# O three slots behind the scores, and nine more probability tiles turned by blocks, in a two-layer graph attention kernel

## The edit

O of items 12 to 47 is computed in slot k+3 instead of k+2. Of these, the items with k % 4 == 1 are turned by blocks as well, which are nine. pt_hi, pt_lo, v, prob, x_bias, p_mid and p_bounce get one more buffer each, row_inv two more. For the late items ScalarE takes pt_hi of the block-turned ones ahead of normalise, and the second DMA step is issued a slot later. The last two of the late items' y are no longer kept in PSUM.

```diff
+    LATE = range(12, 48)
-    IN_PLACE = range(0, 57)
+    IN_PLACE = [k for k in range(0, 57) if k not in (LATE.stop - 2, LATE.stop - 1)]
...
-    BY_BLOCKS = [k for k in range(8, 58) if k % 2 == 0]
+    BY_BLOCKS = [k for k in range(8, 58) if k % 2 == 0 or k in LATE and k % 4 == 1]
...
     def turn_slot(j):
 
+        if j in LATE:
+            return j + 3
         return j + 2 if j < EXTRA else j + 1
...
-        p_mid = [w_in[1, "WvT"], w_in[1, "Wo"]]
+        p_mid = [w_in[1, "WvT"], w_in[1, "Wo"], sb("p_mid2", [P, LC, L])]
...
-        v_hi = [sb(f"v_hi{i}", [P, LC, D], F32R) for i in range(3)]
-        v_lo = [sb(f"v_lo{i}", [P, LC, D], F32R) for i in range(3)]
-        prob = [sb(f"prob{i}", [P, LC, L]) for i in range(2)]
-        pt_hi = sb("pt_hi", [P, LC, L], F32R)
-        pt_lo = sb("pt_lo", [P, LC, L], F32R)
-        x_bias = [sb(f"x_bias{i}", [P, LC, D]) for i in range(4)]
+        v_hi = [sb(f"v_hi{i}", [P, LC, D], F32R) for i in range(4)]
+        v_lo = [sb(f"v_lo{i}", [P, LC, D], F32R) for i in range(4)]
+        prob = [sb(f"prob{i}", [P, LC, L]) for i in range(3)]
+        pt_hi = [sb(f"pt_hi{i}", [P, LC, L], F32R) for i in range(2)]
+        pt_lo = [sb(f"pt_lo{i}", [P, LC, L], F32R) for i in range(2)]
+        x_bias = [sb(f"x_bias{i}", [P, LC, D]) for i in range(5)]
...
-        row_inv = [sb(f"row_inv{i}", [P, LC]) for i in range(2)]
+        row_inv = [sb(f"row_inv{i}", [P, LC]) for i in range(4)]
...
+            def read_prob(r):
+
+                sp.wait_ge(p_bounced[r % 3], (r // 3 + 1) * DMA)
+                for b in range(QUADS):
+                    sp.dma_start(quads(p_mid[r % 3])[b * QUAD:(b + 1) * QUAD], p_bounce_out[r % 3][b]
+                                 ).then_inc(p_loaded[r % 3], DMA)
...
+                if by_blocks(item(k - 1)) and k - 1 in LATE:
+                    read_prob(rank(item(k - 1)))
                 if by_blocks(it):
                     r = rank(it)
                     sp.wait_ge(p_blocks_done, r + 1)
-                    if r >= 2:
-                        sp.wait_ge(p_lo_done, r - 1)
-                    sp.dma_start(p_bounce_in[r % 2], p_blocks[:]).then_inc(p_bounced[r % 2], DMA)
+                    if r >= 3:
+                        sp.wait_ge(p_lo_done, r - 2)
+                    sp.dma_start(p_bounce_in[r % 3], p_blocks[:]).then_inc(p_bounced[r % 3], DMA)
...
-                if by_blocks(it):
-                    r = rank(it)
-                    sp.wait_ge(p_bounced[r % 2], (r // 2 + 1) * DMA)
-                    for b in range(QUADS):
-                        sp.dma_start(quads(p_mid[r % 2])[b * QUAD:(b + 1) * QUAD], p_bounce_out[r % 2][b]
-                                     ).then_inc(p_loaded[r % 2], DMA)
+                if by_blocks(it) and k not in LATE:
+                    read_prob(rank(it))
...
                 if by_blocks(it):
-                    act.wait_ge(p_loaded[rank(it) % 2], (rank(it) // 2 + 1) * DMA * QUADS)
-                    wait_items(act, o_psum, it, lag=1)
-                    nc.scalar.activation(by_block(pt_hi), of_blocks_2(p_mid[rank(it) % 2]),
+                    act.wait_ge(p_loaded[rank(it) % 3], (rank(it) // 3 + 1) * DMA * QUADS)
+                    wait_items(act, o_psum, it, lag=2)
+                    nc.scalar.activation(by_block(pt_hi[it.n2]), of_blocks_2(p_mid[rank(it) % 3]),
                                          ACT.Copy).then_inc(pt_hi_done, 1)
...
                 for old in turned(k):
-                    if k == old.n + 2 and not by_blocks(old):
+                    if k >= old.n + 2 and (old.n in LATE or not by_blocks(old)):
                         high_half_of_pt(old)
                 for old in normal_early(k):
                     if old.n < EXTRA - 1:
                         normalise(old)
                 for old in turned(k):
-                    if by_blocks(old):
+                    if by_blocks(old) and old.n not in LATE:
                         high_half_of_pt(old)
...
-                wait_items(pool, y_done, it, lag=4)
+                wait_items(pool, y_done, it, lag=5)
```

More of the change, by code:

```diff
@@ L44, with __init__ @@
 class Item:
-    def __init__(self, layer, n, b, n2, n3, n4, n8, b2, b4, b6, round, mask, out_due):
+    def __init__(self, layer, n, b, n2, n3, n4, n5, n8, b2, b4, b6, round, mask, out_due):
         self.layer, self.n, self.b = layer, n, b
-        self.n2, self.n3, self.n4, self.n8 = n2, n3, n4, n8
+        self.n2, self.n3, self.n4, self.n5, self.n8 = n2, n3, n4, n5, n8
         self.b2, self.b4, self.b6, self.round = b2, b4, b6, round
@@ L90, in item @@
         return Item(layer, n=k, b=b, n2=k % 2, n8=k % 8, b4=b % 4,
-                    n3=k % 3, n4=k % 4, b2=b % 2, b6=b % 6, round=b // 4, mask=b % 8, out_due=b // 2 * DMA)
+                    n3=k % 3, n4=k % 4, n5=k % 5, b2=b % 2, b6=b % 6, round=b // 4, mask=b % 8, out_due=b // 2 * DMA)
     def wait_items(eng, sem, it, lag=0):
@@ L158, in by_blocks @@
     def by_blocks(it):
-        return it.n in BY_BLOCKS
+        return it is not None and it.n in BY_BLOCKS
     def rank(it):
@@ L238, in in_dram @@
                     for i in range(count)]
-        bounce, p_bounce = in_dram("bounce", 4), in_dram("p_bounce", 2)
+        bounce, p_bounce = in_dram("bounce", 4), in_dram("p_bounce", 3)
         bounce_in, p_bounce_in = ([t.rearrange("a i b e -> (a i) b e") for t in u] for u in (bounce, p_bounce))
@@ L291, in gnn_two_layers @@
         blocks_done = sem("blocks_done")
-        p_bounced = [sem(f"p_bounced{i}") for i in range(2)]
-        p_loaded = [sem(f"p_loaded{i}") for i in range(2)]
+        p_bounced = [sem(f"p_bounced{i}") for i in range(3)]
+        p_loaded = [sem(f"p_loaded{i}") for i in range(3)]
         p_blocks_done, p_lo_done = sem("p_blocks_done"), sem("p_lo_done")
@@ L337, in pt_of @@
         def pt_of(it):
-            return (extra_pt_hi, extra_pt_lo) if it.n == EXTRA else (pt_hi, pt_lo)
+            return (extra_pt_hi, extra_pt_lo) if it.n == EXTRA else (pt_hi[it.n2], pt_lo[it.n2])
         def pt_bank(it):
@@ L510, in transpose_last @@
                     last = nc.tensor.transpose(last_pt[c][:, f, c * P:(c + 1) * P],
-                                               prob[LAST % 2][:, c, f * P:(f + 1) * P],
+                                               prob[LAST % 3][:, c, f * P:(f + 1) * P],
                                                ident[:])
@@ L629, in turn @@
                     pe.wait_ge(pt_lo_done, TURNS[it.n] - 1)
-                transpose4(pt_bank(it), prob[it.n2]).then_inc(pt_psum, 1)
+                transpose4(pt_bank(it), prob[it.n3]).then_inc(pt_psum, 1)
             def o_bank_free(it):
@@ L653, in average @@
                 o_bank_free(it)
-                product(o_bank(it.n), *pt_of(it), v_hi[it.n3], v_lo[it.n3]).then_inc(o_psum, 1)
+                product(o_bank(it.n), *pt_of(it), v_hi[it.n4], v_lo[it.n4]).then_inc(o_psum, 1)
             def average_beside_last(it):
@@ L659, in average_beside_last @@
                 wait_items(pe, y_done, it, lag=1)
-                half_product(o_bank(it.n)[:, 0, :], 0, pt_hi, pt_lo, v_hi[it.n3], v_lo[it.n3])
+                half_product(o_bank(it.n)[:, 0, :], 0, *pt_of(it), v_hi[it.n4], v_lo[it.n4])
                 transpose_last(0)
-                half_product(o_bank(it.n)[:, 1, :], 1, pt_hi, pt_lo, v_hi[it.n3], v_lo[it.n3]).then_inc(o_psum, 1)
+                half_product(o_bank(it.n)[:, 1, :], 1, *pt_of(it), v_hi[it.n4], v_lo[it.n4]).then_inc(o_psum, 1)
                 transpose_last(1)
@@ L667, in slot @@
                 for old in turned(k):
-                    if k == old.n + 2 and not by_blocks(old):
+                    if k >= old.n + 2 and not by_blocks(old):
                         turn(old)
@@ L699, in _ @@
                 pe.wait_ge(pt_lo_done, TURNS[LAST - 1] + 1 + c)
-                half_product(last_o[c], c, last_pt_hi, last_pt_lo, v_hi[end.n3], v_lo[end.n3]).then_inc(o_psum, 1)
+                half_product(last_o[c], c, last_pt_hi, last_pt_lo, v_hi[end.n4], v_lo[end.n4]).then_inc(o_psum, 1)
         @block.scalar
@@ L812, in slot @@
                     wait_items(act, s_masked[c], it)
-                    last = nc.scalar.activation(prob[it.n2][:, c, :], ps_sv[it.n2][:, c, 0, :], ACT.Exp, scale=-1.0,
+                    last = nc.scalar.activation(prob[it.n3][:, c, :], ps_sv[it.n2][:, c, 0, :], ACT.Exp, scale=-1.0,
                                                 bias=neg_max[it.n2][:, c:c + 1],
@@ L819, in slot @@
                         high_half_of_last(0)
-                    last = nc.scalar.activation(v_hi[it.n3][:, c, :], ps_sv[it.n2][:, c, 1, :], ACT.Copy)
+                    last = nc.scalar.activation(v_hi[it.n4][:, c, :], ps_sv[it.n2][:, c, 1, :], ACT.Copy)
                     if k == EXTRA + 1 and c == 0:
@@ L921, in invert @@
                 wait_items(dve, prob_done, it)
-                nc.vector.reciprocal(row_inv[it.n2][:], row_sum[it.n2][:]).then_inc(inv_done, 1)
```

(23 more changed lines are left out.)

## The program it belongs to

```python
def layer(x, adj, Wq, Wk, Wv, Wo, bo, gamma, beta):     # x: 32 x 256 x 256
    Q, K, V = x @ Wq, x @ Wk, x @ Wv
    sc = jnp.einsum('bld,bmd->blm', Q, K) / 16
    mask = adj == 0
    sc = jnp.where(mask, -jnp.inf, sc)
    sc = jnp.where(jnp.all(mask, axis=-1, keepdims=True), 0.0, sc)
    w = jax.nn.softmax(sc, axis=-1)
    out = jnp.einsum('blm,bmd->bld', w, V)
    y = x + out @ Wo + bo
    return layer_norm(y, gamma, beta)
```

## Where the time went without the edit

| what | value |
|---|---|
| time, median of 3 runs | 399.83 us (399.42 to 400.78) |
| the profiled execution's own time | 399.27 us |
| its span | 397.5 us |
| PE (matmuls) busy | 386.2 us, 97% |
| DVE (VectorE) busy | 342.4 us, 86% |
| POOL (GpSimd) busy | 320.0 us, 80% |
| ACT (ScalarE) busy | 318.7 us, 80% |
| DMA queue, share of 16 engines | 53.5%, 66.35 MB |
| granted TensorE clock | 0.995 of full |

### One profiled run, no edit

One profiled execution on the slowest core, in us unless ns is written; L12 is line 12 of the kernel. 1 busy time (PEld: TensorE's weight loads), 2 busy tenths in 40 slices (PEclk: granted clock), 3 DMA queues, 4 the chain that ended last, 5 costly groups with the idle time before them and its releaser, 6 DMA issues. The chain is left out here.

```text
span 397.5 us, 8347 instructions
## 1 busy us (share of the span) xinstructions
PE 386.2 (97%) x2206; PEld 337.8 (85%) x2206; DVE 342.4 (86%) x1230; ACT 318.7 (80%) x963; POOL 320.0 (80%) x286
## 2 busy tenths in 40 slices
PE   7999999999999999999999999999999999999992
PEld 6998998888888888888888888888888888888881
DVE  1578999998998979889898988899898889968997
ACT  3467788878788887978888887889888888968693
POOL 1556678988899888989889898989989898967662
PEclk9999999999999999999999999999999999999997
DMA  7990434876565746646565664657466353422122
GB/s 243 311 326 21 136 102 134 265 211 202 178 205 157 226 152 197 209 128 199 173 212 160 202 222 115 201 170 232 133 193 207 114 155 123 141 79 82 54 80 80
DMA packets 78975, 66.88 MB, mean 168 GB/s; under 512 B 6864, under 2 KB 71632, under 8 KB 78928
## 3 DMA queue, kind: packets, MB, share of 16 engines
q1 hardware_dynamic: 78928, 66.35, 53.5%
HBM read 42.99 MB, written 23.33 MB: 167 GB/s over the span
## 5 line engine op out<-in xcount | busy, mean ns | idle before, releaser
L813 ACT ACTIVATE prob<-ps_sv,neg_max 128x256 f32<-128x256 f32 x128 | 60.7, 474 | 51.9 <-DVE neg_max L928 51.8
L615 PE MATMUL ps_sv<-hc_hi,xt_lo 128*128 128x512 f32 x252 | 98.8, 392 | 0.0
L615 PE MATMUL ps_sv<-hc_lo,xt_hi 128*128 128x512 f32 x252 | 98.1, 389 | 0.0
L615 PE MATMUL ps_sv<-hc_hi,xt_hi 128*128 128x512 f32 x252 | 98.1, 389 | 0.0
L1140 POOL TENSOR_TENSOR rstd<-var_eps,minus_half 128x2 f32<-128x2 f32 x64 | 45.2, 706 | 31.5 <-DVE var_eps L894 31.4
L928 DVE CUSTOM_DVE_ANT_0 ps_sv<-ps_sv,mask 128x256 f32<-128x256 f32 x128 | 54.5, 427 | 18.1 <-PE ps_sv L615 17.5
L1096 POOL TENSOR_TENSOR xt_lo<-xt_in,xt_hi 128x512 fp32r<-128x512 f32 x31 | 40.3, 1301 | 23.5 <-ACT xt_hi L734 23.5
L772 ACT ACTIVATE normal<-centred,rstd 128x256 f32<-128x256 f32 x124 | 56.1, 508 | 0.7 <-issue 0.5
L615 PEld LDWEIGHTS ps_sv<-hc_hi,xt_hi 128*128 128x128 f32 x252 | 47.3, 188 | 10.0
L615 PEld LDWEIGHTS ps_sv<-hc_hi,xt_lo 128*128 128x128 f32 x252 | 47.4, 188 | 9.6
L615 PEld LDWEIGHTS ps_sv<-hc_lo,xt_hi 128*128 128x128 f32 x252 | 47.4, 188 | 9.6
(11 more groups left out here) (166 smaller groups left out, 1126.5 us busy)
## 6 DMA issues: line engine op xcount, KB each, us to landing
xt_in<-in_x_t_dram SPq DMA_DIRECT2D x32, 256.0 KB, 3.8
adj_in<-in_adj_dram SPq DMA_DIRECT2D x32, 256.0 KB, 4.1
x_in<-in_x_dram SPq DMA_DIRECT2D x32, 256.0 KB, 3.4
bounce<-blocks SPq DMA_DIRECT2D x32, 256.0 KB, 3.4
xt_mid<-bounce SPq DMA_DIRECT2D x128, 64.0 KB, 2.1
out_dram<-x_out SPq DMA_DIRECT2D x30, 256.0 KB, 2.7
p_bounce<-p_blocks SPq DMA_DIRECT2D x25, 256.0 KB, 2.1
w_WvT<-p_bounce SPq DMA_DIRECT2D x52, 64.0 KB, 2.0
```

Of the source, the lines that this page charges most:

```text
L615: last = nc.tensor.matmul(ps_sv[it.n2][:, c, :, :], u[:, f, rows], h_and_c(w, k, f), start=(i == 0), stop=(i == len(terms) - 1))
L813: last = nc.scalar.activation(prob[it.n2][:, c, :], ps_sv[it.n2][:, c, 0, :], ACT.Exp, scale=-1.0, bias=neg_max[it.n2][:, c:c + 1], accum_ ...
```

## On the chip

The edit cost 1.1% of the run time.

The changed kernel takes 404.35 us (404.15 to 404.70) beside 400.30 us for the kernel before in the same runs: 1.0106 times as long, 95% interval 1.0092 to 1.0119. The forecast was 396.4 us. The profiled execution has a span of 402.9 us, 5.4 us more than before.

A forecast was written before the change was run, and what follows sets the result against it. TensorE was taken to bound the kernel between items 12 and 50. From 399.8 us, 4.0 us saved on nine turns and 0.6 us added for waits and edge slots gave 396.4 us, range 395.0 to 399.4.

The forecast's parts named there:

- TensorE sets the pace, a turn costs it 0.44 us, nine are 3.96 us: Items 12 to 50: TensorE, busy all 40 us from 200 to 240, bounds the kernel; removing nine turns saves 3.96 us.
- VectorE comes out about even: For each of nine items, VectorE swaps a subtraction for a block turn, so its load stays about the same.
- GpSimd's 22.33 us fit into 22.52 us, with short waits before O of 0.3 to 0.5 us in all: Per four items GpSimd's work rises from 21.03 to 22.33 us in 22.52; short waits before O total 0.3 to 0.5 us.
- The third slot of delay before O gives time and costs nothing but its edges: The third slot gives the DMAs and pt_hi time; pt_lo keeps its place within a GpSimd slot; edges cost about 0.2 us.
- Slots 14 (no O) and 50 (two) cost 0.2 us: At the edges of the delayed range, slot 14 without an O and slot 50 with two cost another 0.2 us or so.
- The way to the other side: O waits for pt_lo in 27 slots, ending near 402 us: Three heavy GpSimd slots fall behind; O waits about 0.5 us in 27 slots, half or more absorbed; chance of slower 0.11.

## Afterwards

### Why the prediction was wrong

The change computes O, the product of the probabilities with the values, a slot later for 36 items, and turns nine more items' probabilities by blocks through HBM instead of by TensorE. The forecast was a gain of 3.4 us; measured was a loss of 4.05 us (404.35 against 400.30).

**The main cause** is VectorE's mask operation, which the diff does not touch. With the change it is issued in the middle of a GpSimd operation and waits for it: the operation takes 1.37 us on average in slots 16 to 47, where it took 0.44 (a slot handles the scores of one of the 64 items). With only this operation put in a form that also writes a row sum and stays at 0.67 us (the mask then has other values, so it is a measurement and not a mend), the changed kernel took 397.01 us (0.9915 of the kernel before, 0.9887 to 0.9942), 7.3 us less than the 404.35. The same edit gave the kernel before nothing (399.83 against 400.0). The wait reaches TensorE at the start of O, by way of GpSimd's pt_lo (the low half of the turned probabilities): there four items lose 0.82 us.

The Trainium skill bears on it: SBUF — State Buffer, section "Who interferes with whom", says that a tensor_scalar in a two-port mode and a GpSimd instruction exclude one another for a whole instruction, and that the form which also writes its accumulator is not among those. The trace agrees on both: 1.27 and 1.54 us for masks that ended 0.28 us after the GpSimd operation, and 0.645 to 0.677 us for all 32 with the accumulator. That the mask ran in a two-port mode is not shown by a row; it is inferred from these waits.

By steps:

- *TensorE sets the pace, a turn costs it 0.44 us, nine are 3.96 us.* Right in size. With the mask in the other form, four items take 22.60 us with the nine turns by blocks and 23.04 us without them: 0.44 us for one turn.
- *VectorE comes out about even.* This is the step that failed. By the count of its operations it held, but its busy time rose from 342.4 to 359.2 us, since a duration in the trace before was taken to be the operation's own. It held hardly any waiting there only by luck of where the mask fell: 1.23 us into a GpSimd operation of 1.30 us.
- *GpSimd's 22.33 us fit into 22.52 us, with short waits before O of 0.3 to 0.5 us in all.* Its work did fit: 21.97 us back to back for four items. But the waits were 0.8 us in every four items, 6.6 us in slots 16 to 47 (187.27 us there against 180.63 with the mask in the other form), and this is the term of the sum that was missed. The sum has to be taken round the loop. The mask waits for GpSimd; on VectorE, var_eps (the variance) comes behind the mask, the low half of h and the masked scores; and GpSimd's rstd (the scale of the layer norm, made from the variance) waits for var_eps. That adds 1.43 us: 23.40 us. Where the mask has no wait, four items with the same GpSimd work take 22.60 us. With 0.8 us of GpSimd's work cut from four items and the mask's wait left in, they took 22.85 us, and the kernel 400.51 us.
- *The third slot of delay before O gives time and costs nothing but its edges.* Half right. It is what the nine need in this order of work: with the nine and without the delay the kernel took 404.44 us, with O waiting for the round trip through HBM even where the masks took 0.38 to 0.41 us (23.22 to 23.34 us for four items). But it also shifts the order of VectorE's work around the mask: the block turns of layer 0's outputs now stand in slots that make no mask (before, one started at 197.51 us, just ahead of the mask at 198.14). The delay without the nine took 403.11 us, with masks of 1.27 us on average; with the mask in the other form it took 399.33 us against 399.77. The delay itself is free.
- *Slots 14 (no O) and 50 (two) cost 0.2 us.* Mis-sized. By the start of the first masked scores of a slot, these are the stretches of the profiled executions in us ("delay alone" has the third slot and not the nine turns):

```
kernel                          slots 0-15   16-47    48-59
before                            96.6       184.5     69.6
changed                           95.5       187.3     72.4
changed, mask in other form       94.3       180.6     73.4
delay alone                       95.5       187.8     70.9
delay alone, other form           94.8       184.1     71.5
```

An O of some 1.4 us goes from the first stretch to the last. Beyond that the last one costs about 1.4 us in the changed kernel (72.4 - 69.6 - 1.4) and about 2.4 us with the mask in the other form; over both edges the net is 1.7 and 1.5 us. That is most of why the kernel with the other mask gains 3.0 us where its middle stretch gains 3.9. Of its 2.4 us, the trace shows 1.58 in one stop of TensorE, in a part where O comes two slots behind again: O waits for pt_lo, pt_lo for pt_hi, and pt_hi for the second DMA step of its round trip (ScalarE, GpSimd, TensorE, one row each):

```profile
338.99 0.63 ACT L756 ACTIVATE pt_hi<-p_mid 128x512 fp32r<-128x512 f32 x1 [1.74 <-DMA p_mid<-p_bounce]
339.70 1.27 POOL L1111 TENSOR_TENSOR pt_lo<-p_mid,pt_hi 128x512 fp32r<-128x512 f32 x1 [1.88 <-ACT pt_hi L756]
341.02 0.39 PE L511 MATMUL ps_o<-v_hi,pt_lo 128*128 128x256 f32 x1 [1.58 <-POOL pt_lo L1111]
```

No run changed this, and the 1.4 us of the changed kernel itself stay open.

- *The way to the other side: O waits for pt_lo in 27 slots, ending near 402 us.* The waits were as named (13.1 us of them at TensorE's weight loads, in 29 times, against 2.5 before), and so was the side. Their reason was not: with all of its subtractions and the mask in the other form, GpSimd kept up at 22.60 us for four items, so it fell behind not by its load but by the stop that the mask makes in each period.

### What to carry to other kernels

A duration in a trace can hold a wait for another engine, or be free of one by luck of its place. When a change moves work in time, look for operations whose minimum and maximum differ much (0.41 and 1.45 us for the mask, already before) and ask what they run beside; then add up each loop that goes through both engines, and not only each engine's sum. Where such an operation stands on the way, a form that is slower but does not wait (0.67 us against 0.41) can be worth several microseconds (7.3 here), if one is found that gives the same values, which the form tried here does not.

### What the runs showed of the hardware

A VectorE operation that waits for GpSimd does not always get its turn when the running operation ends. With the subtractions cut, one mask issued at 329.04 us lasted until 332.25 us, 0.27 us after the third of three GpSimd operations that had started 1.26 and 1.24 us apart. In the changed kernel 30 of the 32 masks met GpSimd at work, and each ended 0.28 to 0.29 us after the operation that had started last before it. A GpSimd operation that starts behind a mask takes 1.48 us in place of 1.30. The form of the mask with a row sum took 0.643 to 0.678 us wherever it stood, in three runs.
